# Cross-attention and expert layer: context and its weights padded to 112 rows, first x in two halves ahead of the other loads, TensorE on a zeroed tile meanwhile

### Which function is being tuned?

```python
x = x + _L0_xattn_ref(_layernorm(x), ctx_768, wq, bq, wk, bk, wv, bv, wo, bo)
x = x + _L0_ffn_ref(_layernorm(x), router_w, router_bias, up_proj, gate_proj, down_proj, sh_gate, sh_up, sh_down)

# _L0_xattn_ref(x, y, ...)
q = (x @ wq + bq);  k = (y @ wk + bk);  v = (y @ wv + bv)      # split into 16 heads of 8
attn = softmax(q @ k^T / sqrt(8));  return (attn @ v) @ wo + bo

# _L0_ffn_ref(x, ...), flat = x as 2048 tokens
topk_scores, topk_idx = top_k(flat @ router_w.T + router_bias, 2);  topk_scores = softmax(topk_scores)
combine[token, topk_idx] += topk_scores
hidden = silu(flat @ gate_e) * (flat @ up_e);  out = sum_e combine_e * (hidden @ down_e)
out = out + (silu(flat @ sh_gate.T) * (flat @ sh_up.T)) @ sh_down.T
```

### What was edited?

The context, the key weights and the value weights get 15 rows of zeros, 112 in place of 97; the engines still read the first 97. The first batch of x is loaded in two halves, one on each queue, each with its own semaphore, and the statistics of a half wait for that half. The context, key and value weights move to the queue of ScalarE behind the second half of x; the query weights move to the queue of SyncE. TensorE runs 18 matmuls on a zeroed tile, written by VectorE, into a bank that is first used much later, before it waits for the context.

```diff
@@ build @@
+WARM = 18
-    C1 = ctx_t.shape[0]
+    CP = ctx_t.shape[0]
+    C1 = wv_rows
...
-        ctx_sb = sb("ctx_sb", [C1, B, SK])
+        ctx_sb = sb("ctx_sb", [CP, B, SK])
...
-        wk_sb = sb("wk_sb", [C1, G, P])
-        wv_sb = sb("wv_sb", [C1, D])
+        wk_sb = sb("wk_sb", [CP, G, P])
+        wv_sb = sb("wv_sb", [CP, D])
+        warm = sb("warm", [P, S], F32R)
...
@@ sync @@
-            sp.dma_start(ctx_sb[:], ctx_t).then_inc(ld["ctx"], 16)
-            sp.dma_start(wk_sb[:], wk).then_inc(ld["wk"], 16)
+            sp.dma_start(x_sb[:, 0, 0:2], x[0].rearrange("(t p) d -> p t d", p=P)[:, 0:2]).then_inc(ld_x0[0], 16)
             sp.dma_start(cst[:], consts).then_inc(ld["consts"], 16)
+            sp.dma_start(wq_sb[:], wq).then_inc(ld["wq"], 16)
             sp.dma_start(bq_sb[:], bq).then_inc(ld["bq"], 16)
-            sp.dma_start(wv_sb[:], wv).then_inc(ld["wv"], 16)
             sp.dma_start(v_mask[:], v_mask_c).then_inc(ld["v_mask"], 16)
             for b in range(1, B):
                 sp.dma_start(x_sb[:, b], x[b].rearrange("(t p) d -> p t d", p=P)).then_inc(ld_x[b], 16)
@@ scalar @@
-            act.dma_start(x_sb[:, 0], x[0].rearrange("(t p) d -> p t d", p=P)).then_inc(ld_x[0], 16)
-            act.dma_start(wq_sb[:], wq).then_inc(ld["wq"], 16)
+            act.dma_start(x_sb[:, 0, 2:4], x[0].rearrange("(t p) d -> p t d", p=P)[:, 2:4]).then_inc(ld_x0[1], 16)
+            act.dma_start(ctx_sb[:], ctx_t).then_inc(ld["ctx"], 16)
+            act.dma_start(wk_sb[:], wk).then_inc(ld["wk"], 16)
+            act.dma_start(wv_sb[:], wv).then_inc(ld["wv"], 16)
@@ vector @@
                 for t in range(T):
+                    if which == 0 and n == 0 and t % 2 == 0:
+                        dve.wait_ge(ld_x0[t // 2], 16)
                     ins = nc.vector.bn_stats(stats[:, which, t], src[:, n, t])
...
-            dve.wait_ge(ld_x[0], 16)
+            nc.vector.memset(warm[:].bitcast(F32), 0.0).then_inc(warm_ready, 1)
@@ tensor @@
+            pe.wait_ge(warm_ready, 1)
+            for _ in range(WARM):
+                nc.tensor.matmul(pd[:], warm[:, 0:P], warm[:], start=True, stop=True)
             pe.wait_ge(ld["ctx"], 16)
             pe.wait_ge(ld["wk"], 16)
...
-                    nc.tensor.matmul(ps[:, 0:B * SK], wk_sb[:, b], ctx_sb[:].rearrange("c b k -> c (b k)"),
+                    nc.tensor.matmul(ps[:, 0:B * SK], wk_sb[0:C1, b], ctx_sb[0:C1].rearrange("c b k -> c (b k)"),
                                      start=True, stop=True).then_inc(ready, 1)
@@ the host's preparation @@
     wv = np.concatenate([a["wv"], a["bv"][None]], 0)
+    pad = -(C + 1) % 16
+    ctx_t = np.concatenate([ctx_t, np.zeros((pad, B, SK), x.dtype)], 0)
+    wk = np.concatenate([wk, np.zeros((pad, G, P), x.dtype)], 0)
+    wv = np.concatenate([wv, np.zeros((pad, D), x.dtype)], 0)
```

More of the change, by code:

```diff
@@ L14 @@
 QUAD = 32
+WARM = 18
 EPS = 1e-5
 def build(nc, x, ctx_t, wq, bq, wk, wv, wo, bo, router_t, router_bias, up, gate, down,
-          sh_gate_t, sh_up_t, sh_down_t, consts, v_mask_c, out):
+          sh_gate_t, sh_up_t, sh_down_t, consts, v_mask_c, out, wv_rows):
     B, S, D = x.shape
@@ L127, in build @@
         ld_x = [sem(f"ld_x{b}") for b in range(B)]
+        ld_x0 = [sem("ld_x0_tiles01"), sem("ld_x0_tiles23")]
+        warm_ready = sem("warm_ready")
         bank_ready = [sem(f"bank{k}_ready") for k in range(6)]
@@ L332, in add_bo @@
             def add_bo(b):
-                pool.wait_ge(ld_x[b], 16)
+                if b == 0:
+                    pool.wait_ge(ld_x0[0], 16)
+                    pool.wait_ge(ld_x0[1], 16)
+                else:
+                    pool.wait_ge(ld_x[b], 16)
                 nc.gpsimd.tensor_tensor(x2[:, b], x_sb[:, b], bo_sb[:].unsqueeze(1).to_broadcast([P, T, D]),
@@ L401, in _ @@
                         act.wait_ge(ld["ctx"], 16)
-                    nc.scalar.activation(ctx_rep[:, b], ctx_sb[:, b].unsqueeze(1).to_broadcast([C1, HG, SK]),
+                    nc.scalar.activation(ctx_rep[:, b], ctx_sb[0:C1, b].unsqueeze(1).to_broadcast([C1, HG, SK]),
                                          ACT.Copy).then_inc(ctx_rep_ready, 1)
@@ L717, in _ @@
                         ins = nc.tensor.matmul(ps[0:z - a, j * D:(j + 1) * D],
-                                               ctx_rep[:, b].rearrange("c h k -> c (h k)")[:, a:z], wv_sb[:],
+                                               ctx_rep[:, b].rearrange("c h k -> c (h k)")[:, a:z], wv_sb[0:C1],
                                                start=True, stop=True)
@@ L891 @@
     aps.append(nc.dram_tensor("out_y", x.shape, F32, kind="ExternalOutput").ap())
-    build(nc, *aps)
+    build(nc, *aps, C + 1)
     r = run_bass_kernel_spmd(nc, [arrays], core_ids=[0])
```

### Where does the old version spend its time?

The page is one execution under the profiler, slowest core; times in us unless marked ns, Lnnn a source line. Parts: engine busy times, 40 slices in busy tenths (PEclk is TensorE's granted clock), DMA queues, the critical chain, the costliest instruction groups (busy, mean ns, idle before and its releaser), DMA issues.

```text
span 204.0 us, 3090 instructions
## 1 busy us (share of the span) xinstructions
PE 176.1 (86%) x1076; PEld 133.3 (65%) x1076; DVE 136.3 (67%) x387; ACT 94.2 (46%) x162; POOL 36.1 (18%) x59
## 2 busy tenths in 40 slices
PE   0007698899589999999999999999999999999991
PEld 0005376744264668988955688998548888989881
DVE  0401789976956589999763399988208888753751
ACT  2002364895497473123987723169364224532220
POOL 4203594039404000160200000040000200000000
PEclk9999979999999999999999999999999999999998
DMA  2107960000000000000010000000100000010002
GB/s 73 41 26 211 216 156 2 0 3 0 2 2 3 0 0 3 0 2 0 3 51 0 0 3 0 0 2 3 53 0 3 0 0 0 3 53 0 0 0 55
DMA packets 11302, 4.94 MB, mean 24 GB/s; under 512 B 4851, under 2 KB 11189, under 8 KB 11286
## 3 DMA queue, kind: packets, MB, share of 16 engines
q1 hardware_dynamic: 10614, 4.41, 8.5%
q10 hardware_dynamic: 672, 0.33, 0.6%
HBM read 3.69 MB, written 1.05 MB: 23 GB/s over the span
## 4 chain that ended last, share of the span: by engine, by line
PE 76%; DVE 8%; DMA 8%; ACT 3%; issue 2%; POOL 1%; SPq 0%; DVEq 0%
PE bank L694 16%; PE bank L777 9%; PE bank L670 8%; PE bank L672 8%; PE bank L671 8%; DMA wk_sb<-in_wk 8%; PE bank L760 5%; PE bank L659 4%; PE bank L678 4%; PE bank L748 4%; DVE neg_max L544 2%; ACT q_st L409 2%; PE bank L740 2%; PE bank L792 2%; PE bank L704 2%
## 5 line engine op out<-in xcount | busy, mean ns | idle before, releaser
L445 ACT ACTIVATE silu<-bank 128x512 f32<-128x512 f32 x36 | 21.5, 598 | 50.0 <-PE bank L672 49.2
L694 PEld LDWEIGHTS bank<-wd_sb,hid 128*128 128x128 f32 x288 | 35.8, 191 | 1.7 <-issue 0.2
L694 PE MATMUL bank<-wd_sb,hid 128*128 128x128 f32 x288 | 36.5, 275 | 0.0
L544 DVE TENSOR_REDUCE neg_max<-bank 128x4 f32<-128x308 f32 x64 | 26.8, 469 | 8.0 <-PE bank L748 8.0
L493 DVE TENSOR_TENSOR hid_u<-bank,silu 128x512 f32<-128x512 f32 (+1 forms) x33 | 22.1, 670 | 13.8 <-PE bank L672 12.6
L418 ACT ACTIVATE probs<-bank 102x512 f32<-102x512 f32 (+1 forms) x48 | 25.6, 611 | 9.2 <-PE bank L760 5.9
L498 DVE TENSOR_TENSOR hid<-bank,hid_u 128x512 f32<-128x512 f32 (+1 forms) x33 | 22.3, 675 | 1.1
L315 POOL TENSOR_SCALAR var_eps<-mean_var 128x4 f32<-128x4 f32 x8 | 1.9, 243 | 106.5 <-DVE mean_var L463 106.5
L704 PE MATMUL bank<-ctx_sb,wk_sb 97*128 97x308 f32 x8 | 4.5, 721 | 16.6 <-DMA wk_sb<-in_wk 16.6
L760 PE MATMUL bank<-q_st,k_bd 128*102 128x512 f32 (+1 forms) x48 | 16.9, 424 | 0.5 <-ACT q_st L409 0.5
L670 PE MATMUL bank<-x2t_hi,wg_hi 128*128 128x512 f32 x36 | 16.4, 456 | 0.0
(11 more groups left out here) (107 smaller groups left out, 300.7 us busy)
## 6 DMA issues: line engine op xcount, KB each, us to landing
x_sb<-in_x SPq DMA_DIRECT2D x3, 256.0 KB, 5.0
out_y<-y_sb SPq DMA_DIRECT2D x3, 256.0 KB, 2.3
wg_sb<-in_gate SPq DMA_DIRECT2D x1, 512.0 KB, 4.4
wu_sb<-in_up SPq DMA_DIRECT2D x1, 512.0 KB, 4.6
wd_sb<-in_down SPq DMA_DIRECT2D x1, 512.0 KB, 4.1
x_sb<-in_x ACTq DMA_DIRECT2D x1, 256.0 KB, 5.7
out_y<-y_sb SPq DMA_DIRECT2D x2, 128.0 KB, 2.7
wk_sb<-in_wk SPq DMA_DIRECT2D x1, 194.0 KB
```

Source lines behind the costliest of these rows:

```text
L445: nc.scalar.activation(silu[:, u % 2], bank("gate", b, g)[:], ACT.Silu).then_inc(silu_done, 1)
L544: nc.vector.tensor_reduce(neg_max[:, t, g * HG:(g + 1) * HG], bank("sq", b, m)[:, 0:GK].rearrange("p (h k) -> p h k", h=HG), AX.X, ALU.max ...
L694: ins = nc.tensor.matmul(acc_of(n, t)[:, t * D:(t + 1) * D], hid[:, u % 3, t * P:(t + 1) * P], wd_sb[:, p], start=(p == 0 and first), stop ...
```

### How long did it take before?

| before | value |
|---|---|
| time, median of 3 | 206.07 us (204.39, 206.07, 206.44) |
| span of the profiled execution | 204.0 us; its own time is not listed apart from the three above |
| PE busy (share of the span) | 176.1 us (86%) |
| DVE busy | 136.3 us (67%) |
| ACT busy | 94.2 us (46%) |
| POOL busy | 36.1 us (18%) |
| mean granted TensorE clock | 0.988 |
| chain that ended last, by engine | PE 76%, DVE 8%, DMA 8%, ACT 3% |
| DMA | 4.94 MB in 11302 packets |

### Did it help?

Change in run time: -6.0%.

The changed kernel takes 192.69 us (median of 4, 192.33 to 195.04) against 205.81 us before (median of 4, 204.39 to 206.44): 13.1 us less, a ratio of 0.940 with a 95% interval of 0.934 to 0.946. In a later comparison it took 193.44 us against 205.86 us, a ratio of 0.941 (0.937 to 0.946).

What follows compares the result with a forecast made beforehand. It took the start to be bound by the key weights' load, landing at 16.5 us. Gains of 9.1, 0.6 and 0.5 us less 0.4 us made 9.8 us: 206.07 to 196.3 us, range 193.8 to 198.8 us.

Steps and rivals of the forecast that it cites:

- the start of the chain: Before the first scores: keys land near 7 us, so the low part of transposed x starts near 13.3, not 22.39: 9.1 us.
- the clock: TensorE at 1.2 GHz only from about 25 to 28.4 us; zero matmuls may avoid or only move that: 0.5 us gained.
- the halves of x: First x loaded in two halves that arrive earlier, at the start of the kernel: about 0.6 us gained.
- the other side: Loads at the start: 112 rows stay unspread, context queues behind x, keys come at 17 us or later; 207 us, no separate chance.
- crowding of the second x by the weight loads: Loads at the start: weight loads now compete with the second batch of x, 0.4 us taken off the gain.

### Why was the prediction wrong?

The forecast was 196.3 us, a gain of 9.8 us with a range down to 193.8 us; measured were 192.69 us and 13.1 us, and 193.44 us and 12.4 us in a later comparison. The direction and the main cause were right. Two terms of the sum were too small, the start of the chain (9.1 us) and the clock (0.5 us), and one was counted that isn't there to be seen, the halves of x (0.6 us).

The main cause: the context and the key weights had 97 rows and travelled on one DMA engine, so that the keys landed at 16.5 us while TensorE did nothing; from 4 to 8 us only a share of 0.07 of the 16 engines was busy, at 24 GB/s. With these tensors padded to 112 rows and nothing else changed, the kernel takes 194.96 us and not 205.93 us, 11.0 us less; with everything else changed and 97 rows kept, it takes 208.98 us, and the keys land at 20.4 us. The forecast named this and put the keys' landing at about 7 us; with the padding alone they were used from 5.96 us. It also priced the other side well: for a transfer that stays on one engine behind x it named 207 us, and 208.98 us is what the kernel with 97 rows and the new order took.

| term of the sum | forecast | what the runs showed |
|---|---|---|
| keys earlier: the low part of the transposed x starts earlier | 9.1 us | 10.4 us with the padding alone (22.39 to 11.98 us); 11.0 us in the kernel's time |
| the earlier halves of x | 0.6 us | nothing clear of noise: 193.07 us in the old order, 193.44 us in the new |
| clock | 0.5 us | 1.9 us in the old order, 1.7 to 2.5 us in the new |
| crowding of the second x by the weight loads | -0.4 us | none seen |
| the last store | 0 | 1.3 us between the two profiles, not shown to be the change's |

- **The first step that failed: x was taken to be ready when it was before.** The forecast let the normalisation of the first x end at 10.56 us as before, put VectorE's three key parts (0.48 us each) and the statistics of the second batch behind it, and so came to 13.3 us for the low part of the transposed x (what the rounded high part leaves, which the query matmuls need too), 9.1 us earlier. But x landed as late as 6.40 us because the same 97 rows held it up. The padding alone brought x to 5.16 us and the end of its normalisation to 9.31 us. The forecast's own sum from there gives about 12.0 us, and 11.98 us were measured. So the chain was read rightly, and its start was wrong.
- **The 0.6 us for the halves was the wrong term for it.** The kernel with padding and zero matmuls in the old order takes 193.07 us, the changed kernel beside it 193.44 us. In the changed kernel x lands at 3.40 us, 1.8 us before the 5.16 us, but these are used up: VectorE then waits 1.5 us for the query weights, which now stand behind the constants, and its three key parts wait for key matmuls, which wait for the end of the zero matmuls at 7.7 us. The low part of the transposed x starts at 11.57 us in one profile and at 12.16 us in another, against 11.96 us in the old order.
- **The second step that failed, and by about as much: the clock was worth more than 0.5 us.** Without the zero matmuls the changed kernel takes 195.15 us, 1.7 to 2.5 us more; in the old order with padding they bring 194.96 to 193.07 us, 1.9 us. Each of these differences alone is little more than its noise, but they agree: none of the eight executions with early keys and no zero matmuls took under 194.07 us, and 11 of 16 with them did. The forecast read a granted clock of 1.00 for the key matmuls of before and counted only the fall at 25 to 28.4 us. But six key matmuls took 3.43 us there and 1.72 us in the changed kernel, so they ran at half speed under a column that showed 1.00. With the padding alone, TensorE stayed at the half rate past 18 us: its query placements come at steps of 0.43 us, in the changed kernel at steps of 0.23 us. In the old order the low part of the transposed x starts at the same time without and with the zero matmuls (11.98 and 11.96 us), but the first row maxima of the scores at 18.73 and 17.34 us and the last output add at 190.45 and 188.08 us.
- **Avoided or only moved?** The forecast left this open. The zero matmuls avoid the half rate of the start. The fall at 25 us is another matter: it is gone with the padding alone, and a fall between 42 and 45 us stands in all six profiles in which the keys came early, with zero matmuls or without. It cost little in the changed kernel: the shift against the kernel before was 11.8 us ahead of it and 11.8 us behind it. In one profile of the changed kernel a second fall stands at 13.5 us, and there the first row maxima came 1.6 us later, 0.6 us of it by slower zero matmuls.
- **The transposes did not wait only behind the key matmuls.** The forecast said so, but they also need the constants, which landed no earlier than 16.8 us, held up by the same rows; with the padding alone they landed 4.7 us after their issue. This did not harm the forecast, since the padding freed both loads; a change that brings only the keys earlier, and leaves the constants as they were, would meet this wait.
- **The weight loads** that follow sooner did not delay the second x noticeably: its statistics started as soon as VectorE had done the key parts, with no wait for the load.

What stays open: whether the longer last store belongs to every execution of the kernel before (with the padding alone, in an execution of 195.80 us, the last add came 9.0 us earlier and the end of the span 10.3 us), and whether the order and halves would pay with the query weights ahead of the constants and with fewer zero matmuls; this wasn't tried. The 0.3 us between the middle and the last add lie in one place, 48 matmuls of attention times values in a row: they take 6.3 us in the three profiles of the old order and 6.0 us in the five of the new; its cause stays open.

### What carries over to other kernels?

Look at the DMA share before the first matmul. Here it stood at 0.07, one engine of 16, and the row count of the transfer on it was what to change, not its place in the queue; a row of ones added to 96 features had made 97, and padding these rows alone brought 205.93 to 194.96 us. A transfer on one engine can also hold up its neighbours: here x on the other queue landed at 6.40 us in place of 5.16 us, and the constants behind it 14.9 us after their issue in place of 4.7 us. So landing times in such a profile aren't the natural ones, and a forecast that keeps them is too small. And compare the duration of one matmul form across stretches and kernels before a clock column is believed at the start of a program.

### What did the runs show of the hardware?

- 97 rows moved at 24 GB/s on a DMA share of 0.07; with 98 rows the kernel was as fast as with 112 (193.35 us in one execution, against 192.33 to 195.26 us in ten with 112).
- With two transfers of 97 rows under way, the issue of the next load on the same queue took 6.00 us; with 112 rows it took 0.42 us.
- The granted clock column shows 1.00 from the start, but TensorE's first matmuls ran at half rate, 1.2 GHz, in every profile: six key matmuls took 3.42 us when they came first and 1.72 us directly behind 18 zero matmuls. Behind 18 zero matmuls and 12.8 us of waiting they took 3.42 us again. The Trainium skill, "TensorE: Matmul & The Clock Gate", section "Part 1: The HAM clock gate", states that the half clock is the default state and that activity releases it. The traces agree, and matmuls on zeros released it here: of the 18 in the changed kernel the longest took 0.79 us and the shortest 0.39 us.
- The point of the rise isn't the same in each execution: the same 18 zero matmuls took 6.25 us in one profile of the changed kernel and 6.84 us in another. With the falls that followed, the last output add moved by 2.7 us (187.39 and 190.07 us). The spread of the changed kernel, 192.33 to 195.26 us, is as wide as all that the zero matmuls bring, so such a step has to be judged by several executions.
